# Attention's reciprocals of three chunks kept in PSUM instead of SBUF

**Profile.** The page is one execution under the profiler, slowest core; times in us unless marked ns, Lnnn a source line. Parts: engine busy times, 40 slices in busy tenths (PEclk is TensorE's granted clock), DMA queues, the critical chain, the costliest instruction groups (busy, mean ns, idle before and its releaser), DMA issues.

```text
span 888.9 us, 15664 instructions
## 1 busy us (share of the span) xinstructions
PE 789.5 (89%) x5051; PEld 687.6 (77%) x5051; DVE 634.5 (71%) x1171; ACT 367.7 (41%) x754; POOL 613.4 (69%) x390
## 2 busy tenths in 40 slices
PE   4899999999999999748898797899999999999763
PEld 3688888888888888637595565778999899998661
DVE  5289999999998998958668556224666566667863
ACT  4314141414242311128668243444565565565420
POOL 0979797979797979550274577774677755557881
PEclk9999999999999999869999999999999999999997
DMA  4850101010101031027152111122555545547785
GB/s 165 293 176 0 48 1 48 1 48 1 47 4 44 14 106 24 1 71 244 57 167 71 39 52 46 55 87 66 153 157 158 159 150 159 156 140 219 228 271 182
DMA packets 61163, 91.29 MB, mean 103 GB/s; under 512 B 25904, under 2 KB 36416, under 8 KB 60704
## 3 DMA queue, kind: packets, MB, share of 16 engines
q1 hardware_dynamic: 51584, 70.95, 26.2%
q0 software_dynamic: 8640, 17.84, 5.8%
q10 hardware_dynamic: 864, 1.57, 0.5%
HBM read 64.11 MB, written 35.67 MB: 112 GB/s over the span
## 4 chain that ended last, share of the span: by engine, by line
PE 39%; POOL 6%; ACT 4%; DVE 4%; issue 3%; DMA 1%; ACTq 0%; POOLq 0%; SPq 0%; DVEq 0%
PE ps L972 12%; PE ps L940 6%; PE ps L931 5%; PE ps L961 3%; PE ps L963 3%; PE ps L962 3%; POOL results_scratch L850 3%; ACT feed_space L1052 2%; PE ps L949 1%; PE ps L901 1%; PE ps L920 1%; PE ps L980 1%; PE ps L893 1%; POOL feed_space L859 1%; POOL feed_space L857 1%
## 5 line engine op out<-in xcount | busy, mean ns | idle before, releaser
L221 POOL TENSOR_TENSOR attend_qk_prod<-attend_qkv 128x2048 f32<-128x2048 f32 x64 | 235.5, 3706 | 63.1 <-ACT attend_qkv L295 63.1
L552 PE MATMUL ps<-attend_qk_prod,ident 128*128 128x256 f32 x1024 | 228.7, 381 | 0.0
L552 PEld LDWEIGHTS ps<-attend_qk_prod,ident 128*128 128x128 f32 x1024 | 194.7, 191 | 28.9
L850 POOL DMA_INDIRECT results_scratch<-feed_space,feed_ex x142 | 141.1, 994 | 80.7 <-DVE feed_space L1364 48.7
L836 POOL DMA_INDIRECT slots_scratch<-feed_h_rows,feed_slot x128 | 126.3, 987 | 92.1 <-DVE feed_slot L1269 53.8
L1082 ACT ACTIVATE feed_space<-ps,b 128x256 f32<-128x256 f32 x284 | 111.5, 475 | 123.9 <-PE ps L963 123.8
L421 DVE TENSOR_REDUCE attend_sums<-attend_pv_prod_dve 128x128 f32<-128x2048 f32 x48 | 107.7, 2271 | 0.0
L414 DVE TENSOR_TENSOR attend_pv_prod_dve<-ps,attend_qkv 128x2048 f32<-128x2048 f32 x48 | 107.2, 2259 | 0.0
L961 PE MATMUL ps<-feed_x_split,w_high 128*128 128x256 f32 x284 | 87.2, 307 | 7.5 <-issue 5.9
L972 PE MATMUL ps<-feed_w,feed_space 128*128 128x128 f32 x688 | 85.1, 277 | 5.8 <-issue 5.7
L295 ACT ACTIVATE attend_qkv<-ps 128x384 f32<-128x384 f32 x64 | 31.4, 491 | 133.8 <-PE ps L542 133.8
(11 more groups left out here) (225 smaller groups left out, 1328.3 us busy)
## 6 DMA issues: line engine op xcount, KB each, us to landing
feed_w<-in_w_parts SPq DMA_DIRECT2D x43, 256.0 KB, 3.0
slots_scratch<-in_blank SPq DMA_DIRECT2D x8, 1153.8 KB, 18.5
feed_ex<-slots_scratch SPq DMA_DIRECT2D x71, 130.0 KB
mod_rows<-in_w_parts SPq DMA_DIRECT2D x28, 256.0 KB
attend_x<-in_x SPq DMA_DIRECT2D x8, 512.0 KB, 5.1
o_scratch<-attend_out SPq DMA_DIRECT2D x8, 512.0 KB, 4.1
merged<-in_x SPq DMA_DIRECT2D x8, 512.0 KB, 3.7
merged<-o_scratch SPq DMA_DIRECT2D x8, 512.0 KB, 5.7
```

The costliest lines, as they stand in the source:

```text
L221: nc.gpsimd.tensor_tensor(qk_prod[c % QK_RING][:, :, :, :], q.unsqueeze(3).to_broadcast([P, D, H, H]), kk.unsqueeze(2).to_broadcast([P, D, ...
L552: last = nc.tensor.matmul(score[g][:, j, :], ident[:, :], flat(qk_prod[c % QK_RING][:, d, :, :]), start=d == 0, stop=d == D - 1)
L850: nc.gpsimd.indirect_dma_start(scr["results"], bass.IndirectOffsetOnAxis(ap=to(ex[m % RX])[:, q, :], axis=0), y[b][:, q, :], None).then_in ...
```

**Starting point.**

| what | us |
|---|---|
| median of 3 executions | 890.81 |
| the profiled execution, its own time | 890.76 |
| its span in the trace | 888.9 |
| PE busy | 789.5 (89%) |
| DVE busy | 634.5 (71%) |
| POOL busy | 613.4 (69%) |
| reciprocal of 128x64 row sums (L430), one | 0.54 |
| reciprocal of 128x8, SBUF to SBUF (L379), one | 0.20 |
| product of probabilities (PSUM) by v (SBUF), 128x2048 (L414), mean of 48 | 2.26 |
| ACT idle, waiting for PE, before the first copy of hT (L286 at 176.80) | 0.50 |
| end of the last division of attention (L444, started at 385.76, 0.28 long) | 386.04 |
| first matmul of the feed-forward stage (L893) | 390.49 |

**Computes.**

```python
Q = proj(Wq, bq); K = proj(Wk, bk); V = proj(Wv, bv)        # n h s d, H = 16, D = 8
scores = jnp.einsum('nqhd,nkhd->nhqk', Q, K) * scale
attn = jax.nn.softmax(scores, axis=-1)
out = jnp.einsum('nhql,nlhd->nqhd', attn, V)
...
x = x + ga * attn_ref(h, ...)
```

**Change tried.** The reciprocals of the first three chunks of a group (48 columns) are written to PSUM, into the place that the fourth chunk's scores had, in a buffer for each group; those of the fourth chunk (16 columns) stay in SBUF, by a reciprocal of their own. The division of three chunks multiplies `sums` (SBUF) by the reciprocals in PSUM; the division of the fourth multiplies `o_acc` (PSUM) by those in SBUF. TensorE, before it writes scores of a group's third and fourth chunk, waits until the division of that group two groups back has read its reciprocals.

```diff
-        total, recip = sb("row_sum", [P, CU * H]), sb("row_recip", [P, CU * H])
+        total, recip_last = sb("row_sum", [P, CU * H]), sb("row_recip_last", [P, H])
...
+        recip = [ps[:, 2 * g + 1, HH:HH + DVE_PV * H] for g in range(2)]
...
-                        nc.vector.reciprocal(recip[:, :], total[:, :]).then_inc(recip_v, 1)
+                        nc.vector.reciprocal(recip_last[:, :], total[:, DVE_PV * H:CU * H])
+                        nc.vector.reciprocal(recip[g], total[:, 0:DVE_PV * H]).then_inc(recip_v, 1)
...
-                r = recip[:, :].rearrange("p (c q) -> p c q", c=CU).unsqueeze(3).to_broadcast([P, CU, H, D])
+                r = recip[g].rearrange("p (c q) -> p c q", c=DVE_PV).unsqueeze(3).to_broadcast([P, DVE_PV, H, D])
                 o = out[b][:, :, g * CU:g * CU + CU, :].rearrange("p q c d -> p c q d")
                 nc.vector.tensor_tensor(o[:, 0:DVE_PV], sums[:, :, :].rearrange("p c (q d) -> p c q d", q=H),
-                                        r[:, 0:DVE_PV], ALU.mult)
+                                        r, ALU.mult)
                 dve.wait_ge(pv_summed, v + 1)
-                nc.vector.tensor_tensor(o[:, DVE_PV], o_acc.rearrange("p (q d) -> p q d", q=H), r[:, DVE_PV],
+                nc.vector.tensor_tensor(o[:, DVE_PV], o_acc.rearrange("p (q d) -> p q d", q=H),
+                                        recip_last[:, :].unsqueeze(2).to_broadcast([P, H, D]),
                                         ALU.mult).then_inc(norm_v, 1)
...
                     c = g * CU + j
+                    if j >= 2:
+                        need(pe, norm_v, v - 1)
                     pe.wait_ge(qk_prod_ready, CU * v + j + 1)
```

**Forecast.** TensorE was taken to set the pace in steady attention and VectorE to lead in the last batch. There 2.73 us gained less 0.15 for the split gave 2.6: 890.8 - 2.6 = 888.2 us, range 886.8 to 889.7.

**After the run.** About level: a run takes 0.26% less time than it did.

| | before | after |
|---|---|---|
| median, us | 890.24 (21 executions, 887.65 to 894.63) | 887.81 (21 executions, 886.05 to 890.92) |
| ratio | | 0.9974, 95% interval 0.9964 to 0.9984 |
| span of the profiled execution, us | 888.9 | 886.4 |

The kernel became 2.4 us faster by the medians; by the interval of the ratio the gain lies between 1.4 and 3.2 us (0.0016 and 0.0036 of 890.24). Lines of the kernel after are numbered a few higher: the division of three chunks is L444 there (L441 before), that of the fourth L447 (L444), the row maximum L390 (L388), the reciprocals L432 and L433 (L430).

The account below looks back on a forecast made before the run.

Parts of the forecast that it names:

- the division is long because GpSimd works beside it: Three-chunk division, two SBUF operands: 0.56 us beside idle GpSimd, 3.07 us among its score products, 3.64 us in the last batch.
- the seven earlier batches bring nothing: Steady attention: VectorE saves some 2.5 us per batch, but waits for TensorE's scores, so the saving becomes idle time.
- TensorE's new wait: Steady attention: met early, as the division it needs ends about 178.3 and the third chunk's scores start 8 us later.
- the last batch gains the whole shortening: Last batch, VectorE leading: division 3.08 us shorter, next row maximum limited by scores, starting about 363.95 not 366.68; 2.7 us gained.
- The split reciprocal: Reciprocals of 48 and 16 columns taking 0.44 and 0.25 us: 0.15 us more, of which one counts in the tail.
- The feared case: PSUM reciprocals 0.7 us dearer, TensorE waiting 0.2 to 0.7 us in seven batches; about 893 us; any slowing held 0.04.
- The sum: Whole kernel: 2.73 - 0.15 = 2.6 us earlier, the feed-forward stage moving as a whole, to 888.2 us.
- the outcome held likeliest: Whole kernel faster by over 0.2%, chance 0.77; within 0.2% had 0.19, slower 0.04.

**Why the prediction came out as it did.**

**The main cause.** The change shortened seven divisions of VectorE that each stood behind a GpSimd instruction, and one of them counts, the one in the last batch of attention: it fell from 3.64 to 0.54 us, and VectorE, which sets the end of attention only there, finished 1.45 us earlier (38.84 instead of 40.29 us from that batch's first row maximum to its last division). With the reciprocals in PSUM for that one division alone the stretch took 38.73 us; with them there for all the others and not for it, 40.39 us. These 1.45 us are the part of the gain whose cause is shown; the median fell by 2.4 us.

**That the division is long because GpSimd works beside it: right.** With both operands left in SBUF and GpSimd held still for 2.9 us around it, the same division took 0.55 us and the stretch 38.73 us. In the kernel before it started at 348.15, 0.43 us into the third of GpSimd's four products (347.72 to 351.38), and ended 0.41 us behind that product, at 351.79. The Trainium skill's page "SBUF — State Buffer", section "Who interferes with whom", says that a VectorE instruction with two SBUF inputs contends with a GpSimd instruction that reads SBUF, and that the contention is an exclusive lock in which the order of issue decides who blocks. By the same section a VectorE instruction with at most one SBUF input does not contend outside the 2-port performance modes, and a `tensor_tensor`, as the division is, has no such mode. The traces here agree: 3.64 us for two SBUF inputs beside a product, 0.54 us with one of them in PSUM, 0.55 us with two and GpSimd idle.

**That the seven earlier batches bring nothing: right.** Each was to save VectorE some 2.5 us that TensorE would turn into waiting; it was six divisions, of 3.01 to 3.09 us, not seven, as the division in question is that of the batch before and the first batch has none. Over 282 us of steady attention TensorE was busy 276.12 us before and after. VectorE's work fell by 13.9 us, and its waits for TensorE grew by 9.6 us (scores) and 3.5 us (the fourth chunk's sums) between 100 and 340 us. The stretch from the row maximum of the first batch's second group to that of the last batch's first took 282.47 us before and after.

**That TensorE's new wait, for the division two groups back before it overwrites the reciprocals, costs nothing: right.** The only wait that the trace shows for TensorE between 100 and 340 us is an old one, 4.9 us for the copies of hT in both kernels.

**That the last batch gains the whole shortening, up to where the scores are ready (2.7 us): wrong, 1.56 us.** The step that failed is the one from the division to the next row maximum. It took the scores as the only thing that VectorE could come to wait for. Between the two stands the division of the fourth chunk, which reads sums that TensorE finishes 350.10 - 345.75 = 4.35 us behind the row maximum. Before, VectorE got there 5.96 us behind it and found them done; after, it stood waiting 1.45 us and started at 4.40 us. So 3.10 us of shortening became 1.56 us, and the next row maximum (364.40) still came 1.25 us behind the scores (349.17 + 13.98 = 363.15). With that division put behind the row sums the stretch fell by another 0.72 us, to 38.12 us; the rest went into a wait for ScalarE.

**The split reciprocal: over-sized, and counted once instead of twice.** One reciprocal of 64 columns became two, of 16 and 48. Forecast were 0.15 us more for one group of the last batch. In the traces the next product starts 0.47 us behind the first reciprocal instead of 0.46, because the two overlap, and is itself 0.04 us longer (2.27 for 2.22 or 2.23). That is some 0.05 us a group. As VectorE never came to wait for the scores of the last group, both groups of the last batch count: 0.11 us, the difference between 38.84 us and the 38.73 us with no split in the stretch. The feared case, that writing PSUM makes the reciprocals 0.7 us dearer and TensorE wait in seven batches, did not occur.

**The sum, and the luck in it.** Forecast were 2.6 us, by the mechanism it is 1.56 - 0.11 = 1.45 us. The median fell by 2.4 us, near the forecast, but not for its reasons alone, and that nearness is luck. Luck too is that the outcome held likeliest, faster by over 0.2%, came true: 1.45 us are 0.16% of 890.24 us. In the two executions profiled the span fell by 2.5 us, of which 0.77 lie in the start, ahead of the first changed instruction, 1.45 in the last batch, and 0.3 in the feed-forward stage. Over six executions of related kernels the start varied by 3.2 us and the feed-forward stage by 7.0 us with no relation to the change, so these parts are read as scatter. 1.45 us is the lower end of what the interval allows (1.4 to 3.2 us). The kernel with that one division alone was 1.5 us faster by the medians and the kernel with all the others 0.2 us, together 1.7 us, which speaks against a large part beyond the mechanism; but the scatter is too wide to exclude one. Whether some part of the rest repeats was not settled.

**What to carry to other kernels.**

An instruction of VectorE with two SBUF inputs beside GpSimd can cost nearly a whole GpSimd instruction more (here 3.1 us, beside products of 3.66 us). An operand in PSUM (0.54 us), or a place in the program where GpSimd is idle (0.55 us), removed that. It pays only where VectorE leads, here one batch of eight. When an instruction on the path shrinks, go through every wait between it and the next known limit, also those that ended long ago in the trace before: the first of them to end late is the new limit. And where the time scatters more than the effect, compare stretches between two fixed instructions.

**What the runs showed that was not expected.**

The blocked instruction need not be large. In the kernel before, an operation on 128x8 elements with two SBUF inputs, in the start of the program, took 3.42 us; in the kernel after, where it is the same instruction, it took 0.19 us. What decided was how far the GpSimd product beside it had come: before, it began 0.27 us behind the product's start at 27.86, after, 0.13 us ahead of the next one's start at 27.49. In the six profiled executions it took 0.19 to 3.42 us, and ended each time within 0.05 us of the end of a GpSimd product. The rows of the two timelines, before and after:

```profile
28.13 3.42 DVE L381 SCALAR_TENSOR_TENSOR attend_offset<-attend_moment,attend_rstd 128x8 f32<-128x8 f32 x1
```

```profile
27.36 0.19 DVE L383 SCALAR_TENSOR_TENSOR attend_offset<-attend_moment,attend_rstd 128x8 f32<-128x8 f32 x1
```

This cost nothing. The long one held up ScalarE, which waited 3.72 us for it, but TensorE read what ScalarE made of it 12.66 us behind its start in both kernels (at 40.79 and 40.02 us), and the row maximum of batch 0's group 1 came 35.15 us behind it in both.

GpSimd pays too, a little. In the kernel before, its fourth product of the last batch started at 351.34 us, while the division ran on to 351.79, and took 3.98 us, the one ahead of it 3.66 us. All four together took 14.86 us there and 14.87 us in the kernel that kept the long division there, but 14.59, 14.55 and 14.56 us in the three kernels whose division had an operand in PSUM.
